# Conv attention divides its probabilities by row sums ahead of the product with the values; local attention's inputs get a third buffer and load early

### What is the reference?

```python
# layer 0, 8 heads of 32, after a group norm
k_map, q_map, v_map = (proj(Wk), proj(Wq), proj(Wv))      # 1x1 projections
logits = jnp.einsum('bndl,bndkl->bnkl', kc, qp + rel[None, :, :, :, None])   # 49 window positions
attn = jax.nn.softmax(logits, axis=2)
out = jnp.einsum('bnkl,bndkl->bndl', attn, vp)
...
# layer 1, local attention, 4 heads of 64, window of 5 tokens
scores = jnp.einsum('bshd,bswhd->bshw', q, k_win) / np.sqrt(hd).astype(np.float32)
scores = jnp.where(valid[None, :, None, :], scores, -jnp.inf)
attn = jax.nn.softmax(scores, axis=-1)
o = jnp.einsum('bshw,bswhd->bshd', attn, v_win).reshape(Bq, Sq, D)
return o @ out_w.T + out_b
```

### What does the change do?

Local attention holds three sets of inputs (`LBUF`), which are allocated around the token projections; the first three chunks are loaded by SyncE before it stores the last pair of chunks of the projections, and the loops over the chunks are unrolled, with constant waits. Its constants are set by GpSimd in the stage before.

Conv attention takes each row's sum from the exponential (`accum_out`), inverts the four sums of a step and multiplies the probabilities by them on VectorE before the transposes; the products with ones and the division behind the products are gone. The window buffer of the first strip is allocated around both stages: its one-hot rows and its maps are loaded while the second image is projected. The first values are loaded by ScalarE's queue instead of SyncE's.

The maps' v staging has four buffers instead of two, and the wide weight buffer lies in the space of `cmap`.

```diff
+        naug0 = [sb(f"hnaug0{g}", [P, HPG, WROWS, WP]) for g in range(NHG)]
         c_stored, r_stored, w_stored = sem("g_c_stored"), sem("g_r_stored"), sem("g_w_stored")
-        project_maps(nc, io, sc, cmap, rowsc, colsc, c_stored, r_stored, w_stored)
-        window_attention(nc, io, sc, c_stored, r_stored, w_stored)
-
-
-def project_maps(nc, io, sc, cmap, rowsc, colsc, c_stored, r_stored, w_stored):
-
+        ld_h, ld_s = ([sem(f"h_{n}{x}") for x in range(2)] for n in ("ld_h", "ld_s"))
+        project_maps(nc, io, sc, cmap, rowsc, colsc, naug0, c_stored, r_stored, w_stored, ld_h[0], ld_s[0])
+        window_attention(nc, io, sc, naug0, c_stored, r_stored, w_stored, ld_h, ld_s)
+
+
+def load_window_maps(nc, sc, eng, naugs, u, done):
+
+    img, strip = divmod(u, STRIPS)
+    for g in range(NHG):
+        eng.dma_start(naugs[g][0:HD, :, :, :].rearrange("p h a b -> p h (a b)"),
+                      sc["nmap"][img, g * P:(g + 1) * P, strip * SROWS * WP:strip * SROWS * WP + WIN].rearrange("(h p) n -> p h n", p=HD)).then_inc(done, 16)
+
+
+def load_onehots(nc, io, eng, naugs, g, done):
+
+    for h in range(HPG):
+        eng.dma_start(naugs[g][HD:AUG, h, :, :].rearrange("p a b -> p (a b)"), io["onehot"]).then_inc(done, 16)
+
+
+def project_maps(nc, io, sc, cmap, rowsc, colsc, naug0, c_stored, r_stored, w_stored, ld_h, ld_s):
+
+    NVB = 4
     with ExitStack() as ctx:
...
         nstage = sb("gnstage", [P, 2, CT, 8 * WP])
-        vstage = sb("gvstage", [VTILE, 2, 2, C])
+        vstage = sb("gvstage", [VTILE, NVB, 2, C])
...
-        bdwide = sb("gbdwide", [P, NHG, WCOLS, HPG, WIDE])
+        wide_size = NHG * WCOLS * HPG * WIDE
+        bdwide = (cmap[:, :, :, :, :, :].rearrange("p k s t r c -> p (k s t r c)")[:, 0:wide_size]
+                  .rearrange("p (g r h c) -> p g r h c", g=NHG, r=WCOLS, h=HPG))
...
-            if kind == "v" and b * NVG + s >= 2:
-                eng.wait_ge(vstored[s % 2], 16 * ((b * NVG + s) // 2))
+            if kind == "v" and b * NVG + s >= NVB:
+                eng.wait_ge(vstored[s % NVB], 16 * ((b * NVG + s) // NVB))
+            if b == 0 and i in (c_start, c_start + 1):
+                eng.wait_ge(step, 10)
...
+                    if b == 1:
+                        sp.wait_ge(padded, NHG)
+                        for g in range(NHG):
+                            load_onehots(nc, io, sp, naug0, g, ld_h)
+                        for half in nstored:
+                            sp.wait_ge(half, 16 * NCH // 2)
+                        load_window_maps(nc, sc, sp, naug0, 0, ld_s)
...
+                g.wait_ge(cleared, 2)
+                for naug in naug0:
+                    nc.gpsimd.memset(naug[AUG // 32 * 32:P, :, :, :], 0.0).then_inc(padded, 1)
...
-        naug = [[sb(f"hnaug{x}{g}", [P, HPG, WROWS, WP]) for g in range(NHG)] for x in range(2)]
+        naug = [naug0, [sb(f"hnaug1{g}", [P, HPG, WROWS, WP]) for g in range(NHG)]]
         xres = sb("hxres", [P, 2, CT, CHUNK])
         ident = sb("hident", [P, P])
-        ones = sb("hones", [P, HD])
+        psum = sb("hpsum", [TILE, 2, HPG])
+        rsum = sb("hrsum", [TILE, 2, HPG])
...
+        def load_values(eng, m):
+            u, x = divmod(m, TILES)
+            img, strip = divmod(u, STRIPS)
+            for b, (r0, nr) in enumerate(KBLK):
+                rows = sc["vmap"][img, (strip * SROWS + r0) * WP + x * TCOLS:(strip * SROWS + r0) * WP + x * TCOLS + 1, :]
+                src = bass.AP(rows.tensor, rows.offset, [[WP * C, nr], [C, WCOLS], [1, C]])
+                eng.dma_start(vwin[0:nr * WCOLS, m % NV, b, :], src).then_inc(ld_v[m % NV], 16)
...
                 load_strip(0)
-                for m in range(NV):
-                    load_values(m)
+                load_res(0)
                 load_strip(1)
-                for u in range(2):
-                    load_res(u)
+                load_res(1)
                 for m in range(U * TILES):
...
-                        ge(t, (expd, n * HPG + heads[-1] + 1), free)
+                        ge(t, (scaled, n * HPG + heads[-1] + 1), free)
...
-                    for part in range(2):
-                        for b in range(len(KBLK)):
-                            for h in range(HPG):
-                                w = vwin[0:NK[b], x, b, g * P + h * HD:g * P + (h + 1) * HD] if part == 0 else ones[0:NK[b], :]
-                                last = nc.tensor.matmul(acc[h * HD:(h + 1) * HD, g, part * P:part * P + TILE], w,
-                                                        probT[0:NK[b], g, h, b, :], start=b == 0, stop=b == len(KBLK) - 1,
-                                                        tile_position=(0, h * HD))
+                    for b in range(len(KBLK)):
+                        for h in range(HPG):
+                            last = nc.tensor.matmul(acc[h * HD:(h + 1) * HD, g, 0:TILE], vwin[0:NK[b], x, b, g * P + h * HD:g * P + (h + 1) * HD],
+                                                    probT[0:NK[b], g, h, b, :], start=b == 0, stop=b == len(KBLK) - 1,
+                                                    tile_position=(0, h * HD))
...
-                for x in range(2):
-                    for g in range(NHG):
-                        a.wait_ge(padded[x][g], 1)
-                        for h in range(HPG):
-                            a.dma_start(naug[x][g][HD:AUG, h, :, :].rearrange("p a b -> p (a b)"), io["onehot"]).then_inc(ld_h[x], 16)
+                for m in range(NV):
+                    load_values(a, m)
+                for g in range(NHG):
+                    a.wait_ge(padded[1][g], 1)
+                    load_onehots(nc, io, a, naug[1], g, ld_h[1])
 
                 def exps(n, g):
                     ge(a, (t_done, (n - 1) * 3))
                     for h in range(HPG):
                         ge(a, (maxed, n * 2 + h // 2 + 1))
                         nc.scalar.activation(prob[:, g, h, :], score[0:TILE, h, 0:NKEY], ACT.Exp,
-                                             bias=nmax[:, g, h:h + 1]).then_inc(expd, 1)
+                                             bias=nmax[:, g, h:h + 1], accum_out=psum[:, g, h:h + 1]).then_inc(expd, 1)
...
                 def finish(n, i, half, x, g):
-                    ge(v, (pv_done, n + 1),
-                       (scaled, n - 1))
-                    nc.vector.reciprocal(rden[:, g, :], acc[:, g, P:P + TILE]).then_inc(inverted, 1)
-                    ge(v, (inverted, n + 1), (added, n - 1))
-                    nc.vector.tensor_tensor(att[:, g, :], acc[:, g, 0:TILE], rden[:, g, :], ALU.mult).then_inc(scaled, 1)
+                    ge(v, (pv_done, n + 1))
                     if x == 0 and g == 0:
                         ge(v, (ld_r[half], (i + 1) * 16))
-                    ge(v, (scaled, n + 1))
                     res = xres[:, half, g, :].rearrange("p (a b) -> p a b", b=WW)[:, :, x * TCOLS:(x + 1) * TCOLS]
-                    nc.vector.tensor_tensor(res, res, att[:, g, :].rearrange("p (a b) -> p a b", b=TCOLS), ALU.add).then_inc(added, 1)
+                    nc.vector.tensor_tensor(res, res, acc[:, g, 0:TILE].rearrange("p (a b) -> p a b", b=TCOLS), ALU.add).then_inc(added, 1)
+
+                def share(n, g):
+                    ge(v, (expd, (n + 1) * HPG))
+                    nc.vector.reciprocal(rsum[:, g, :], psum[:, g, :]).then_inc(inverted, 1)
+                    ge(v, (inverted, n + 1))
+                    for h in range(HPG):
+                        nc.vector.tensor_scalar(prob[:, g, h, :], prob[:, g, h, :], rsum[:, g, h:h + 1], None, ALU.mult).then_inc(scaled, 1)
 
                 maxima(0, 0)
+                share(0, 0)
 
                 def body(i):
                     for n, half, x, g in steps(i):
                         if g == 0 or x + 1 < TILES or half == 0 or unless_last(i, NI):
                             maxima(n + 1, 1 - g)
                         copies(n, g)
+                        if g == 0 or x + 1 < TILES or half == 0 or unless_last(i, NI):
+                            share(n + 1, 1 - g)
...
+LBUF = 3
+
+
 def token_projections(nc, io, sc):
 
-
-
+    with ExitStack() as ctx:
+        sb = lambda n, s, d=F32: ctx.enter_context(nc.sbuf_tensor(n, s, d))
+        sem = lambda n: ctx.enter_context(nc.semaphore(n))
+        q = sb("lqb", [P, LBUF, 2, CT, CHUNK])
+        k = sb("lkb", [P, LBUF, CT, CHUNK + 2 * HALF])
+        val = sb("lvb", [LKEY, LBUF, TPC, C])
+        mask = sb("lmaskb", [TILE, LBUF, TPC, LKEY])
+        ident = sb("lident", [P, P])
+        ones = sb("lones", [P, LHD])
+        inputs = (q, k, val, mask, ident, ones)
+        ld_w, ld, consts = sem("l_ld_w"), [sem(f"l_ld{i}") for i in range(LBUF)], sem("l_consts")
+        stored, zeroed = [sem(f"i_stored{i}") for i in range(2)], sem("i_zeroed")
+        project_tokens(nc, io, sc, inputs, ld_w, ld, consts, stored, zeroed)
+        attend_locally(nc, io, sc, inputs, ld_w, ld, consts, stored, zeroed)
...
+def load_local(nc, io, sc, sp, inputs, ld, c):
+
```

(146 more changed lines are left out.)

51 lines of the change are left out of this document (9 added, 42 removed).

### What did one profiled run look like?

The page is one execution under the profiler, slowest core; times in us unless marked ns, Lnnn a source line. Parts: engine busy times, 40 slices in busy tenths (PEclk is TensorE's granted clock), DMA queues, the critical chain, the costliest instruction groups (busy, mean ns, idle before and its releaser), DMA issues. The chain is left out here.

```text
span 4916.5 us, 97539 instructions
## 1 busy us (share of the span) xinstructions
PE 4247.8 (86%) x34400; PEld 2493.6 (51%) x34400; DVE 3103.5 (63%) x5255; ACT 2411.7 (49%) x3724; POOL 486.3 (10%) x394
## 2 busy tenths in 40 slices
PE   6949889899454999999999999999998688874995
PEld 3537666656443444444444444455544344443994
DVE  3226656566555777777777777777774387874333
ACT  1114444455222455555555555555555366654662
POOL 0000000000000000000000000000000356632331
PEclk9979999999776899999999999999999899987996
DMA  3453444356334102020110202020001323214436
GB/s 124 119 118 74 94 88 87 89 172 210 104 99 104 37 39 57 30 57 31 49 46 31 57 30 58 30 57 39 30 31 41 104 83 101 89 45 138 126 92 188
DMA packets 290177, 392.84 MB, mean 80 GB/s; under 512 B 84755, under 2 KB 264783, under 8 KB 280946
## 3 DMA queue, kind: packets, MB, share of 16 engines
q1 hardware_dynamic: 265442, 290.29, 22.5%
q10 hardware_dynamic: 12592, 69.02, 3.4%
q0 software_dynamic: 11776, 28.14, 1.7%
HBM read 193.42 MB, written 193.85 MB: 79 GB/s over the span
## 5 line engine op out<-in xcount | busy, mean ns | idle before, releaser
L1524 ACT ACTIVATE kprob<-kscore 128x896 f32<-128x896 f32 x1400 | 1278.2, 917 | 948.4 <-PE kscore L1478 948.4
L1554 DVE TENSOR_REDUCE kpart<-kmps 128x1 f32<-128x448 f32 x2744 | 1580.5, 620 | 255.1 <-PE kmps L1462 248.3
L1488 PE MATMUL kacc<-kprob,kvs 128*64 128x448 f32 x5600 | 1303.9, 543 | 10.0 <-ACT kprob L1524 10.0
L1462 PE MATMUL kmps<-kks,kqs 96*64 96x448 f16 x5488 | 924.2, 359 | 27.1 <-DMA kvs<-scratch_gv 25.8
L1478 PE MATMUL kscore<-kqs,kks 97*64 97x448 f16 x5600 | 773.6, 354 | 14.1 <-DMA kqs<-kmt 7.8
L1462 PEld LDWEIGHTS kmps<-kks,kqs 96*64 96x64 f16 x5488 | 318.8, 109 | 504.6 <-DVE kpart L1554 213.9
L1478 PEld LDWEIGHTS kscore<-kqs,kks 97*64 97x64 f16 x5600 | 325.0, 110 | 455.7 <-issue 321.3
L1488 PEld LDWEIGHTS kacc<-kprob,kvs 128*64 128x64 f32 x5600 | 381.3, 137 | 239.8 <-ACT kprob L1524 103.3
L650 PE MATMUL hscore<-hnaug,hcaug 128*112 128x280 f32 x896 | 256.2, 429 | 96.4 <-DMA hnaug<-in_onehot_dram 46.8
L583 ACT COPY hprobT<-htps 100x448 f32<-100x448 f32 x224 | 109.2, 535 | 325.8 <-PE htps L665 325.7
L650 PEld LDWEIGHTS hscore<-hnaug,hcaug 128*112 128x112 f32 x896 | 155.7, 184 | 162.7 <-issue 100.8
(11 more groups left out here) (266 smaller groups left out, 5359.6 us busy)
## 6 DMA issues: line engine op xcount, KB each, us to landing
scratch_xrows<-kfill ACTq DMA_DIRECT2D x56, 1040.0 KB, 3.9
ext<-scratch_xrows SPq DMA_DIRECT2D x56, 260.0 KB, 3.1
hcaug<-scratch_caug SPq DMA_DIRECT2D x28, 462.0 KB
cy<-scratch_yrows SPq DMA_DIRECT2D x28, 448.0 KB, 12.5
hnaug<-scratch_nmap SPq DMA_DIRECT2D x28, 434.0 KB
hvwin<-scratch_vmap SPq DMA_DIRECT2D x112, 100.0 KB
kqs<-scratch_gq SPq DMA_DIRECT2D x48, 196.0 KB, 5.9
kks<-scratch_gk SPq DMA_DIRECT2D x24, 392.0 KB, 7.5
```

What stands on the lines that cost most here:

```text
L1462: last = nc.tensor.matmul(mps[h * QT:(h + 1) * QT, m % NMB, 0:CHUNK], qs[target][0:SPLIT, chunk, h, j * QT:(j + 1) * QT], ks[target][0:SPL ...
L1488: ins = nc.tensor.matmul(acc[at:at + 2 * HD, 0:CHUNK], vs[s][:, kt, h, :, :].rearrange("p a d -> p (a d)"), prob[:, kt % NPB, h, :], start ...
L1524: nc.scalar.activation(prob[:, kt % NPB, :, :], score[:, kt % 2, :, 0:CHUNK], ACT.Exp, scale=float(HD) ** -0.5).then_inc(expd, 1)
L1554: nc.vector.tensor_reduce(part[:, j, kc:kc + 1], mps[:, m % NMB, 0:CHUNK], AX.X, ALU.max).then_inc(reduced, 1)
```

### What were the times without the change?

| what | value |
|---|---|
| time, median of 3 runs | 4924.43 us |
| the profiled execution's own time | 4918.25 us |
| its span | 4916.5 us |
| busy: TensorE, VectorE, ScalarE | 86%, 63%, 49% |
| granted TensorE clock over the span | 0.932 of full speed |
| local attention, VectorE operations of one tile (L1246, L1250, L1253, L1258, L1262) | 0.63 + 0.64 + 0.17 + 1.56 + 0.39 us |
| a multiplication by scalars of 128x3136 f32 in SBUF on VectorE (L377) | 1.90 us |
| window attention, maxima, one of 112x560 f32 (L752) | 0.74 us |

### What was predicted before the run?

Five places, each bounded by something else: local attention by loads, then VectorE; conv attention's loop by nearly full TensorE, then a closed chain. 4924 - 125 - 22 - 18 - 25 = 4734 us, range 4680 to 4785.

### Did it help?

Run time went down by 4.4%.

The changed kernel takes 4710.06 us (median of 4 runs, 4708.02 to 4710.94) against 4929.0 us (median of 4 runs, 4918.21 to 4934.37) for the kernel before on the same chips: a ratio of 0.9558, 95% interval 0.9539 to 0.9576.

The account below looks back on a forecast made before the run.

Parts of the forecast that it names:

- Local attention: Bounded by its loads, scores waiting 131.9 us for the mask; a third buffer and earlier first loads take 125 us off.
- Conv attention's start: It waits 46.8 us for one-hot rows; early loads and a separate values queue take 22 us off, c rows still loading.
- The maps: Value projection stalls on two staging buffers; four return most of 25 us, 18 taken since onehot loads precede second image's stores.
- Conv attention's loop: Dropping ones products saves 0.6 us of 5.02 a step, but a 4.8 us chain leaves 0.2: 25 us over 112 steps.
- The way to a slower kernel: Conv attention's chain grows, steps near 7 us, 112 steps cost 220 us more, kernel ends at 4980 us; slower: chance 0.02.

### Why was the prediction right in the time and wrong in several of its steps?

The kernel was forecast at 4734 us (4680 to 4785) and took 4710.06, 219 us faster. The main cause is local attention's third set of input buffers. With two sets, and all else changed, the kernel took 4805.04 us, so it is worth 95.0 us. Then comes conv attention's softmax: with its products with ones and its old division put back the kernel took 4773.07 us, so the new form is worth 63.0 us. With only the products put back and not read, it took 4784.95 us, 74.9 us more than without them (69.6 by the traces). The two added v staging buffers are worth 22 us by the traces and 29.6 by the time, with the early loads where the change put them.

- **Local attention, forecast 125 us: right, 118.8 us in the trace.** It was said that a buffer was loaded again too late, and that VectorE at 3.4 us a tile would remain. The scores' 131.9 us of waiting for the mask are gone, chunks follow each other in 13.26 us instead of 22.9, which is 3.3 us a tile, and VectorE is busy 171 of 180 us. Of the 118.8 us, 101.6 are the third buffer by the traces (348.1 us from the last projection product to global attention with two sets, 246.5 with three); of the rest 12 us is the earlier start by the early loads (19.7 us from the last projection product to the first score with two sets, 31.9 before). With three sets, and so five more early loads, that stretch is 28.9 us, which the 101.6 are net of.
- **Conv attention's start, forecast 22 us: the size came out, 23.3, by luck.** It was said that the start waits for the one-hot rows and that loading them early, with a queue of its own for the values, takes that wait off. The gap between the last product of the maps and the first score did fall from 47.2 to 23.9 us, and what ends it is now the load of the c rows, as was said. The step that failed is what the values' own queue costs: it is ScalarE's, which issued loads until 333.33 us, and TensorE then waited 22.47 us for the first exponentials. They start 49.8 us behind the maps instead of 54.3, so all this gave 4.5 us. The other 19.4 us come from the residual input, which the forecast did not name: its load stood behind twelve value loads before, the first addition waited 20.58 us for it, and now it does not wait. From the last product of the maps to the first addition it is 64.5 us instead of 88.4. That is read from the two traces; no run moved these loads alone.
- **The maps, forecast 18 us faster with four staging buffers: wrong, 5.1 us slower.** Two steps failed. The first is the price of the early loads: 7 us were left for them, and they cost 23. They stand in SyncE's queue ahead of the second image's first n store: eight one-hot loads and two map loads are issued from 153.76 to 164.7 us, and the evacuations, with two n buffers, stood still until 183.71 us, TensorE for 18.65 us. With the same loads issued behind the stores the maps ended at 261.9 us instead of 284.8 and the kernel took 4691.89 us. The second is what the added buffers could return: 25 us of idle TensorE, 14.8 from 80 to 120 us and 10.2 from 200 to 240 us, were put down to the two staging buffers. But 14.0 of the first 14.8 us are one wait for the statistics of the second image, and the change leaves it, with 13.3 us. The v products of the kernel before waited 8.8 us in all for their evacuations. With the early loads out of the way the maps gained 17.8 us (279.7 to 261.9). That this is near the 18 of the forecast is chance, as those were 25 less 7 for the loads.
- **Conv attention's loop, forecast 25 us: too small, 72.0.** Two terms failed. The step was put at 4.8 us by a chain of exponentials with sums 2.07, reciprocal 0.2, multiplications 1.2, half the transposes and a copy 1.0, semaphores 0.3; it measured 2.05 + 0.21 + 1.19 + 1.11 = 4.56 us. The other terms add up to 4.47, so the 0.3 for semaphores is what was too large; 0.09 is left for it. That makes 50 us for 111 steps instead of 25. TensorE's own work is nearly as long as this chain (it is busy 11.62 of 12 us from 657 to 669 us), which is why the products with ones, put back, bring the step to 5.02 us. The other 21 us were not forecast at all: in the kernel before, steps inside the loop's body took up to 10.4 us, TensorE waiting up to 3.9 us for nothing that another engine does. With the products with ones issued again and unread, 13 such waits were there, against 4 in the changed kernel, and the step was 5.02 us.
- **The way to a slower kernel** was a chain of 7 us: an exponential with its sum at 0.9 us, a multiplication at 0.6. They took 0.47 and 0.30 us each in steady order. With these prices the forecast's own terms make 7.5 us and not 7, so its 4980 us was some 55 us too low for that case.

The sum came out because the misses had opposite signs: 23 us too much gain for the maps and 47 too little for the loop.

The 21 us that were not forecast, waits of TensorE that no other engine ends, bear on a page of the Trainium skill. Its page "Runtime: NRT & Kernel Launch", section "Instruction fetch mechanics", says that TensorE's instruction memory holds 2048 instructions, is refilled in blocks of 16 KiB (256 instructions) by a DMA queue of its own, and that a taken branch outside the window has to wait for its target. The traces agree in part. All kernels wait at the ends of the loop's body, up to 4.6 us in the changed one. The block shows as a packet of the instruction queue: in the 12 us around the longest step inside the loop's body of the kernel before (DMA view, 672 to 684 us) it is one of 0.02 MB, among data that fill the DMA engines at nine tenths or more for over half of the time:

```profile
DMA  9999999899999999999999765876866877885774
...
q1 hardware_dynamic: 769, 1.62, 89.6%
q8 instruction: 1, 0.02, 0.8%
```

In the kernel before, the long steps also come back at the same places of the 16-step body (steps 9, 25, 57 and, weaker, 73 and 89; steps 34, 66 and 82), as blocks of instructions would. The page adds that the fetch within straight code is mostly hidden. Here it was not, if these are fetches: 24 products and 24 weight loads with ones in a step of 136 instructions made the difference. That they are fetches held up behind data is argued from place and packet, not shown by a run. Another reading stands untested: the body of 16 steps has 2176 matrix and weight-load instructions with the products with ones and 1408 without, so its length may decide and not how dense it is; but the shorter body still waits at its ends. The page's 2048 lies between the two.

The cost of one of the four multiplications by the inverse sums was forecast without a row of its own. The Trainium skill's page "VectorE: DVE Perf Modes", section "Mode 2×_2P", says that a tensor-scalar operation on fp32 in SBUF makes two results a cycle because its second read port is free. This case's trace agrees where the operation is long: 3136 elements in 1.90 us are 1.65 a nanosecond, while the maxima read 560 elements out of PSUM in 0.74 us, 0.76 a nanosecond. The 280 elements of a multiplication here took 0.30 us in a row of four, 0.94 a nanosecond, with a fixed part in it.

### What carries over to other kernels?

Read for how long a buffer's reload may take: here it was 12.7 us from the last use to landing, against 5 us of work left in the other buffer, and one more buffer turned 22.6 us a chunk into 13.3. Put a load that nobody needs soon behind the stores that free staging buffers, not ahead of them in the same queue; early loads that took 23 us off a gap cost 23 us where they were put. When a wait gets shorter, look at the next one behind it: the gap ahead of the first score closed by 23.3 us, and 18.8 of them were lost again at once, because ScalarE was still issuing loads and the first exponential followed the first score 25.9 us later instead of 7.1. Products that only sum rows are not free in a loop where TensorE is nearly full: here they cost 69.6 us of conv attention by the traces.

### What did the runs show of the hardware that was not expected?

- An exponential with a sum on ScalarE is two instructions: the activation, 0.50 us for 112x280 f32, and a read of the accumulator, 0.21 us, which overlap; one started every 0.47 us, where the exponential without a sum took 0.42 (four in 1.67 us before the change).
- A stall of TensorE costs more than its length. Behind a 4.22 us wait at a loop's end the eight score products of the changed kernel took 4.07 us at a granted clock of 0.50 (647.1 to 651.1 us), the lower of its two levels, 1.2 GHz; in the steady loop they took 2.14 at 1.00 (658.3 to 660.3 us), which is 2.4 GHz. In the kernel before, the granted clock was 0.77 over 705 to 720 us with such a wait and 1.00 over 690 to 705 without.

```profile
647.07 4.07 PE L674 MATMUL hscore<-hnaug,hcaug 128*112 128x280 f32 x8 [4.22 <-issue]
...
658.25 2.14 PE L674 MATMUL hscore<-hnaug,hcaug 128*112 128x280 f32 x8
```
